# Context stage: x turned by layout from the fifth pair on, its layer norm folded into v, with deviations sent through memory

### What does this kernel compute?

```python
def _layernorm(x, axis=-1, eps=1e-05):
    m = jnp.mean(x, axis=axis, keepdims=True)
    v = jnp.var(x, axis=axis, keepdims=True)
    return (x - m) / jnp.sqrt(v + eps)

def _L0_xattn_ref(visual_features, text_features, Wv, bv, Wt, bt):
    v = jnp.einsum('bsd,hd->bsh', visual_features, Wv) + bv       # H = 128
    t = jnp.einsum('bsd,hd->bsh', text_features, Wt) + bt
    dots = jnp.einsum('bih,bjh->bij', v, t)
    vn = jnp.linalg.norm(v, axis=-1)
    tn = jnp.linalg.norm(t, axis=-1)
    denom = jnp.maximum(vn[:, :, None] * tn[:, None, :], EPS)
    return dots / denom

x = x + _L0_xattn_ref(_layernorm(x, axis=-1), ctx_768, ...)
x = x + _L0_attn_ref(_layernorm(x, axis=-1), ...)
x = x + _L0_ffn_ref(_layernorm(x, axis=-1), ...)
```

### What does the change do?

For the first four pairs (TURNED = 4) the stage stays nearly as it is. From the fifth on:

- x also comes from memory in turned layout (xT, 256 KB a pair, one more load on the same queue), and TensorE projects it raw, with weights that have their column mean taken out (wvc_s). L1194's transposes, VectorE's normalising and ScalarE's copy of the turned x fall away.
- v is then v times the token's deviation: VectorE adds the deviation times the bias, reading the product from PSUM, and ScalarE squares what VectorE has written.
- The deviations lie one token to a partition and are needed along the free dimension. ScalarE stores them to memory (1 KB a pair) at the end of its step i for pair i+3, and at the end of step i+1 loads them back, broadcast to all partitions.
- The norm of v moves on TensorE from the end of a step to the middle of the next.
- GpSimd makes two small products more for each pair; the cosine is multiplied in two halves, each with its column of 1/deviation.

All diff pieces below are cut to the core.

```diff
 # SyncE
                     need(sp, s["t_psum"], i - 3)
+                    if not isinstance(i, int) or i >= TURNED:
+                        sp.dma_start(xT_s[:, k], xT[bass.ds(i, 1)].rearrange("o p j -> (o p) j")).then_inc(ctx_in[k], 16)
                     sp.dma_start(ctx_in_sb[:, k], ctxT[bass.ds(i, 1)].rearrange("o p j -> (o p) j"))\
 # GpSimd, for pair j + 5
+                    pool.tensor_scalar(pair_vareps[:, p], pair_mv[:, p, :, 1], LN_EPS, 1.0 / LOG_SCALE, ALU.add, ALU.mult)
+                    pool.tensor_tensor(pair_rstd[:, pair], pair_vareps[:, p], mhalf[:, :].broadcast_to([P, 2]), ALU.pow)
+                    pool.tensor_tensor(pair_rvar[:, pair], pair_rstd[:, pair], pair_rstd[:, pair], ALU.mult)
+                    pool.tensor_tensor(pair_std[:, pair], pair_vareps[:, p], pair_rstd[:, pair], ALU.mult)
 # VectorE, step j: v = j + 1, b = j - 1
+                if paired(j + 5) and not opening:
+                    raw_statistics(j + 5, (k + 1) % 4, p)
+                    statistics(j + 5, p)
                 if paired(b):
                     need(dve, s["tok_sum"], b + 1)
                     for h in range(2):
                         raw = dve.bn_stats(stats[:, h, :], rows(b * 2 + h))
                     raw.then_inc(s["stats_raw"], 1)
+                if paired(v) and not (isinstance(v, int) and v < TURNED):
+                    need(dve, s["v_psum"], v + 1)
+                    need(dve, s["dots_psum"], v - 1)
+                    need(dve, std_in[p], arrivals(v - TURNED, p, 2, 16))
+                    dve.scalar_tensor_tensor(vT[:, p, :].rearrange("f (h t) -> f h t", h=2),
+                                             std_b[:, p, :].rearrange("f (t h) -> f h t", h=2), xbs_s[:, :],
+                                             bank(p, 2 * P).rearrange("f (h t) -> f h t", h=2), ALU.mult, ALU.add)\
+                        .then_inc(s["v_sbuf"], 1)
+                    dve.tensor_tensor(vnorm[:, q, :], bank(column)[:, 2 * P:2 * P + 2], pair_rvar[:, bass.ds(j * 2, 2)],
+                                      ALU.mult).then_inc(s["vnorm_sbuf"], 1)
                     need(dve, s["dots_psum"], j + 1)
 ...
-                    dve.scalar_tensor_tensor(cos[:, q, :], rnorm[:, q, :], LOG_SCALE ** 0.5, bank(3), ALU.mult, ALU.mult)\
-                        .then_inc(s["cos_sbuf"], 1)
+                    for h in range(2):
+                        c = slice(h * SC, (h + 1) * SC)
+                        made = dve.scalar_tensor_tensor(cos[:, q, c], rnorm[:, q, c], pair_rstd[:, bass.ds(j * 2 + h, 1)],
+                                                        bank(3)[:, c], ALU.mult, ALU.mult)
+                    made.then_inc(s["cos_sbuf"], 1)
 # ScalarE, step i = t; Ln and Exp of pair i - 2 stand ahead of this
-                    act.activation(vsq[:, p, :], bank(1, 2 * P), ACT.Square, bias=xbv_s)
-                    act.activation(vT[:, p, :], bank(1, 2 * P), ACT.Identity, bias=xbv_s).then_inc(s["v_sbuf"], 1)
-                if paired(n):
+                    if isinstance(t, int) and t < TURNED:
 ...
+                    else:
+                        need(act, s["v_sbuf"], t + 1)
+                        act.activation(vsq[:, p, :], vT[:, p, :], ACT.Square).then_inc(s["vsq_ok"], 1)
+                if paired(n) and isinstance(n, int) and n < TURNED:
                     need(act, s["a_xT_psum"], n + 1)
                     act.activation(pair_xnT[:, q, :], bank(0), ACT.Copy).then_inc(s["a_xT"], 1)
 ...
                     act.activation(tT[:, p, :], both, ACT.Identity, bias=xbt_s)
                     act.activation(tsq[:, p, :], both, ACT.Square, bias=xbt_s).then_inc(s["t_sbuf"], 1)
+                if paired(i + 2) and not turned(i + 2):
+                    need(act, s["std_out"], arrivals(i + 2 - TURNED, 0, 1, 16))
+                    need(act, s["v_sbuf"], i + 1)
+                    act.dma_start(std_b[:, p, :],
+                                  deviations[bass.ds(i + 2, 1)].rearrange("o p h -> o (p h)").broadcast_to([P, 2 * P]))\
+                        .then_inc(std_in[p], 16)
+                if paired(i + 3) and not turned(i + 3):
+                    need(act, s["a_std"], i + 3 - TURNED + 1)
+                    act.dma_start(deviations[bass.ds(i + 3, 1)].rearrange("o p h -> (o p) h"),
+                                  pair_std[:, bass.ds(i * 2 + 6, 2)]).then_inc(s["std_out"], 16)
 # TensorE
-                        mm = pe.matmul(bank(1, 2 * P), wv_s[:, c, :], pair_xnT[:, p, c * 2 * P:(c + 1) * 2 * P],
+                        if raw:
+                            mm = pe.matmul(bank(p, 2 * P), wvc_s[:, c, :], xT_s[:, k, c * 2 * P:(c + 1) * 2 * P],
 ...
-                if paired(n):
+                if isinstance(n, int) and 0 <= n < TURNED:
 ...
+                if paired(u) and not (isinstance(u, int) and u < TURNED):
+                    norm_of_v(u, q, q)
 ...
-                    for j in range(2):
-                        mm = pe.matmul(bank(1)[:, 2 * P + j:2 * P + j + 1], vsq[:, p, j * P:(j + 1) * P], ones[:, 0:1],
-                                       start=True, stop=True)
-                    mm.then_inc(s["vnorm_psum"], 1)
```

More of the change, by code:

```diff
@@ L42 @@
 LN_EPS, ATT_EPS, COS_EPS = 1e-5, 1e-8, 1e-8
-ZEROED, CONSTS = 8, 12
+ZEROED, CONSTS = 6, 12
+TURNED = 4
 LO, HI = 8, 28
@@ L107, in arrivals, with context_arrivals, build @@
     return (t - slot) * (each // ring) + each
-def build(nc, x, ctxT, wvT, wtT, xb, wqT, wkT, avT, woT, bq, bk, bv, bo, boc, woN, routerT, w1, w2, b1T, b2, out):
+def context_arrivals(t, slot):
+    if isinstance(t, int):
+        return 16 + 32 * (t // 4)
+    return (t - slot) * 8 + 16
+def build(nc, x, xT, ctxT, wvT, wtT, xb, wqT, wkT, avT, woT, bq, bk, bv, bo, boc, woN, routerT, w1, w2, b1T, b2, out):
     routed = nc.dram_tensor("routed", ((E + 1) * REGION, REC), F32).ap()
+    deviations = nc.dram_tensor("deviations", (NB, P, 2), F32).ap()
     ctx = ExitStack()
@@ L173, in build @@
         vT, vsq = (arena[:, 4096 + n * 2 * D:4096 + (n + 1) * 2 * D].rearrange("p (s j) -> p s j", s=2) for n in range(2))
+        std_b = arena[:, 2048:2048 + 4 * P].rearrange("p (s j) -> p s j", s=2)
+        wvc_s = arena[:, 2048 + 4 * P:2048 + 4 * P + KC * H].rearrange("p (c h) -> p c h", c=KC)
+        pair_rstd, pair_rvar, pair_std = (arena[:, 3072 + n * NT:3072 + (n + 1) * NT] for n in range(3))
         norm, rnorm, cos = (arena[:, 5120 + n * 4 * SC:5120 + (n + 1) * 4 * SC].rearrange("p (s j) -> p s j", s=2)
@@ L275, in build @@
         ctx_in = [sem(f"ctx_in{n}") for n in range(4)]
+        std_in = [sem(f"std_in{n}") for n in range(2)]
         kd_in = [sem(f"kd_in{n}") for n in range(2)]
@@ L407, in _ @@
                                pattern=[[-1, P]], channel_multiplier=1).then_inc(s["first_made"], 1)
+            for tile, value in ((pair_rstd, LOG_SCALE ** 0.5), (pair_rvar, LOG_SCALE)):
+                pool.memset(tile[:, 0:2 * TURNED], value).then_inc(s["vnorm_unit"], 1)
             def later_consts(i):
-                if i < 4:
+                if i < 2:
                     pool.memset(arena[:, i * 1024:(i + 1) * 1024], 0.0).then_inc(s["zeroed"], 1)
-                elif i < 6:
+                elif 4 <= i < 6:
                     half = 2 * NPAIR * VW
@@ L434, in context_step, with deviation @@
             def context_step(j, k):
-                n, p, q = j + 4, k % 2, k % 2
-                if paired(n):
+                p, q = k % 2, k % 2
+                def deviation(n, p):
+                    pair = bass.ds(n * 2, 2)
+                    need(pool, s["a_stats"], n + 1)
+                    need(pool, s["a_rstd"], n - 1)
+                    need(pool, s["a_std"], n - TURNED - 1)
+                    pool.tensor_scalar(pair_vareps[:, p], pair_mv[:, p, :, 1], LN_EPS, 1.0 / LOG_SCALE, ALU.add, ALU.mult)\
+                        .then_inc(s["a_vareps"], 1)
+                    need(pool, s["a_vareps"], n + 1)
+                    pool.tensor_tensor(pair_rstd[:, pair], pair_vareps[:, p], mhalf[:, :].broadcast_to([P, 2]), ALU.pow)\
+                        .then_inc(s["a_rstd"], 1)
+                    need(pool, s["a_rstd"], n + 1)
+                    pool.tensor_tensor(pair_rvar[:, pair], pair_rstd[:, pair], pair_rstd[:, pair], ALU.mult)
+                    pool.tensor_tensor(pair_std[:, pair], pair_vareps[:, p], pair_rstd[:, pair], ALU.mult)\
+                        .then_inc(s["a_std"], 1)
+                n = j + TURNED
+                if isinstance(j, int) and 0 <= n < TURNED:
                     need(pool, s["a_stats"], n + 1)
@@ L442, in context_step @@
                     need(pool, s["a_xn"], n - 1)
-                    pool.tensor_tensor(pair_rstd[:, p], pair_vareps[:, p], mhalf[:, :].broadcast_to([P, 2]), ALU.pow)\
+                    pool.tensor_tensor(open_rstd[:, p], pair_vareps[:, p], mhalf[:, :].broadcast_to([P, 2]), ALU.pow)\
                         .then_inc(s["a_rstd"], 1)
+                if isinstance(j, int) and j == 0:
```

(76 more changed lines are left out.)

77 lines of the change are left out of this document (37 added, 40 removed).

### Where does the old version spend its time?

One profiled execution on the slowest core, in us unless ns is written; L12 is line 12 of the kernel. 1 busy time (PEld: TensorE's weight loads), 2 busy tenths in 40 slices (PEclk: granted clock), 3 DMA queues, 4 the chain that ended last, 5 costly groups with the idle time before them and its releaser, 6 DMA issues.

```text
span 524.0 us, 14624 instructions
## 1 busy us (share of the span) xinstructions
PE 503.1 (96%) x4324; PEld 397.5 (76%) x4325; DVE 349.2 (67%) x1054; ACT 348.4 (66%) x837; POOL 243.4 (46%) x405
## 2 busy tenths in 40 slices
PE   7999999998999999999999999989999999999992
PEld 5555555565788888788878888768989999999992
DVE  4688666646798989898998989996653232323231
ACT  2776777667888998888888888887353434343430
POOL 3466555345334545564555556551763333232322
PEclk9999999999999999999999999999999999999997
DMA  8954446101111344334333323338567666766620
GB/s 299 356 196 152 161 157 213 51 1 32 31 33 28 94 121 115 87 104 118 95 104 106 88 77 80 85 101 260 174 208 242 199 226 189 230 184 213 190 84 10
DMA packets 45858, 71.99 MB, mean 137 GB/s; under 512 B 15904, under 2 KB 33954, under 8 KB 45808
## 3 DMA queue, kind: packets, MB, share of 16 engines
q1 hardware_dynamic: 41920, 62.29, 39.3%
q0 software_dynamic: 3456, 8.85, 4.6%
q10 hardware_dynamic: 432, 0.26, 0.2%
HBM read 54.21 MB, written 11.60 MB: 126 GB/s over the span
## 4 chain that ended last, share of the span: by engine, by line
PE 83%; DVE 4%; issue 4%; DMA 3%; POOL 1%; SPq 1%; ACT 1%; DVEq 0%; POOLq 0%; ACTq 0%
PE psum L1381 12%; PE psum L1394 12%; PE psum L1323 8%; PE psum L1273 6%; PE psum L1160 6%; PE psum L1294 5%; PE psum L1281 5%; PE psum L1241 5%; PE psum L1335 4%; PE psum L1203 3%; PE psum L1210 3%; PE psum L1172 3%; PE psum L1175 3%; PE psum L1186 3%; PE psum L1214 2%
## 5 line engine op out<-in xcount | busy, mean ns | idle before, releaser
L1381 PEld LDWEIGHTS psum<-arena,ring 128*128 128x128 f32 x640 | 77.3, 192 | 3.0 <-issue 1.2
L1381 PE MATMUL psum<-arena,ring 128*128 128x128 f32 x640 | 78.1, 275 | 0.6 <-ACT arena L1104 0.6
L1394 PE MATMUL psum<-w_s,arena 128*128 x320 | 76.0, 381 | 0.0
L1098 ACT ACTIVATE arena<-psum 128x256 f32<-128x256 f32 x40 | 15.4, 384 | 87.5 <-PE psum L1160 64.2
L923 DVE TENSOR_TENSOR arena<-psum,tok 128x256 f32<-128x256 f32 x40 | 17.0, 424 | 84.6 <-PE psum L1394 83.2
L1394 PEld LDWEIGHTS psum<-w_s,arena 128*128 128x128 f32 x320 | 57.8, 190 | 6.5
L486 POOL TENSOR_TENSOR ov<-o_n,v_s 128x256 f32<-128x256 f32 x32 | 23.5, 734 | 83.6 <-DVE o_n L690 83.6
L1070 ACT ACTIVATE arena<-kT 16x256 f32<-16x256 f32 x128 | 52.5, 410 | 1.5
L541 POOL DMA_INDIRECT out<-arena,token_of x40 | 39.9, 998 | 19.8 <-POOL token_of L533 14.1
L1104 ACT ACTIVATE arena<-psum,b_s 128x128 f32<-128x128 f32 x160 | 45.4, 374 | 3.7 <-PE psum L1381 2.2
L791 DVE TENSOR_REDUCE smax<-psum 128x16 f32<-128x1024 f32 x32 | 39.0, 1218 | 1.6 <-PE psum L1294 0.4
(11 more groups left out here) (190 smaller groups left out, 1127.5 us busy)
## 6 DMA issues: line engine op xcount, KB each, us to landing
ring<-w SPq DMA_DIRECT2D x40, 512.0 KB, 3.7
w_s<-ctxT SPq DMA_DIRECT2D x15, 768.0 KB, 4.5
w_s<-w SPq DMA_DIRECT2D x16, 448.0 KB
slot_rec<-routed SPq DMA_DIRECT2D x40, 132.0 KB, 3.3
tok<-x SPq DMA_DIRECT2D x16, 256.0 KB, 4.9
v_swap<-v_s SPq DMA_DIRECT2D x64, 64.0 KB, 2.0
arena<-kT SPq DMA_DIRECT2D x128, 16.0 KB
routed<-pad_rec SPq DMA_DIRECT2D x1, 1980.0 KB, 10.8
```

The costliest lines, as they stand in the source:

```text
L1381: mm = pe.matmul(hid_bank(p)[:, f * P:(f + 1) * P], w1_s[:, r, c * F + f * P:c * F + (f + 1) * P], xgT[:, p, c * P:(c + 1) * P], start=c = ...
L1394: mm = pe.matmul(bank(2 + q, D), hidT[:, q, f * P:(f + 1) * P], w2_s[:, bass.ds(e * (FC * D) + f * D, D)], start=f == 0, stop=f == FC - 1)
```

### How fast was the old version?

| what | us |
|---|---|
| median of 3 runs | 528.26 (526.40 to 528.56) |
| the profiled execution's own time | 525.88 |
| its span in the profile | 524.0 |
| context stage in it, from TensorE's first matmul for t to the last L1233 | 9.0 to 113.7 |

### What happened to the run time?

The kernel now needs 4.5% more time.

| kernel | median us | against the kernel before, beside it | ratio, 95% interval |
|---|---|---|---|
| with the change, 10 runs | 549.62 (546.57 to 554.67) | 526.14 | 1.0454 (1.0412 to 1.0496) |

The change makes the kernel 23.5 us slower. The profiled execution of it took 554.6 us, near the upper end of its runs, with a span of 552.9 us, so the gap between the two traces (28.9 us in span) is some 5 us larger than the gap between the medians. Ratios leave out one run in a slower state, which only the kernel with v moved ahead had (554.35 us; the median of its other three is 549.65).

A forecast was written before the change was run, and what follows sets the result against it. Prediction: TensorE bounds the context stage before; the change closes an 8.0 us loop over other engines, 1.4 us over a step: 10 x 1.4 less 1.6 is 12 us slower, giving 540 us, range 530 to 550.

The forecast's parts named there:

- TensorE bounds the stage before, and the transposes are worth 12 x 0.44 = 5.3 us.: Context stage: TensorE bounds a 6.59 us step; twelve pairs lose 0.44 us of transposes each, 5.3 us if nothing else waits.
- The change closes a loop: Context stage: the engines besides TensorE form a loop from cosine to cosine, open before because ScalarE read v from PSUM.
- The loop takes 8.0 us a step, and costs 12 us.: Context stage: 8.0 us is 1.4 more than a step before; ten steps show it, less 1.6 us slack, 12 us.
- The deviations have a step for each hop: Deviations through memory: over 6 us for each hop against landings of 4.4 us for big loads, so no wait expected.

### Why the kernel got slower, and where the prediction went wrong

**The main cause.** The change is slower by 23.5 us because three waits stand in places of the engines' own orders where they close cycles from one step of the pipeline to the next, each longer than the 6.05 to 6.6 us that TensorE needs for a step. The work itself got less: with the waits cut TensorE is busy for 495.7 us, against 503.1 before. The cycles are: in the opening, through the read of the norm of v (11.5 us a step); in the middle, from cosine to cosine through VectorE's statistics (7.06 us); and on ScalarE, from the store of the deviations through its landing to their load (8.1 us). Cut one behind the other, each kernel against the kernel before beside it, the difference goes from +23.5 us to +17.9 (the load of the deviations issued by SyncE and not by ScalarE), to +6.8 (also the norm of v of the first four pairs read at the end of VectorE's step, as before the change), to -6.3 (also v ahead of the statistics on VectorE, with the store of pad records held back, which alone moved nothing, and which the two kernels ahead of this one also issue behind the last load). So ScalarE's wait is worth 5.6 us, the late read of the norm in the opening 11.1 and the loop through VectorE 13.1 (with about 4 us of noise to either side), in this order of cutting and in no other. They hide each other: cutting the loop through VectorE alone gave nothing (550.9 against 549.6 us), as the cycle on ScalarE still took 8.1 us a round, and restoring the norm alone gave 6 us.

Step by step:

- *TensorE bounds the stage before, and the transposes are worth 12 x 0.44 = 5.3 us.* Right. With all waits cut, a step is 6.05 us where it was 6.59 (0.54 us less, 0.44 of it the transposes), and the kernel 6.3 us faster than before.
- *The change closes a loop: cosine, GpSimd's sum, statistics, v, its square, two copies of t, Ln, Exp, cosine.* Right in every link by the trace after the change, and the experiment bears it out: with that loop alone left, middle steps are 7.05 to 7.13 us and the kernel is 6.8 us over the one before; with v moved ahead of the statistics they are 6.05.
- *The loop takes 8.0 us a step, and costs 12 us.* Too long by 0.9 us. It takes 7.06 us without the other waits and 7.1 to 7.4 with them. The two DMA issues were counted at 0.35 us each on ScalarE, but the store's issue at 73.44 us runs beside the copy that starts at 73.45; and one instruction behind another on the same engine starts 0.1 us before the record of the first ends (copies of 1.10 us start 0.99 us apart). So the loop by itself costs 6.8 us against the kernel before, and not 12. In the change as it was made the loop is not even the slowest cycle of the middle, as the next point shows.
- *The deviations have a step for each hop, over 6 us against 4.4 us for a big load, so no wait comes of them.* Wrong. The stores took 4.2 to 9.6 us to land although they are only 1 KB, 7.4 in the mean of the nine in the middle, more than the step that they had. And the wait was not VectorE's, where the data are used, but ScalarE's, which must see the store landed before it may issue the load; the next store stands behind that load, and so do Ln and Exp of another pair. That makes a cycle of 8.1 us, landing and 0.7 us more, in the change; with the two VectorE orders mended it still held the mean step at 7.7 us (536.1 us for the kernel), and with the load issued by SyncE, the landings as slow as before, steps fell to 6.05 us (518.9). The prediction compared a landing time with a step and did not ask what the engine that waits does next. The Trainium skill says in "DMA: Bandwidth & Descriptors" (Anatomy of one DMA, told there for GpSimd's path) that any semaphore wait happens on the issuing sequencer before dispatch. The trace agrees for ScalarE: its load went out at 119.20 us, when the store issued at 109.58 had landed (9.6 us), and Ln, whose norms were ready, only at 120.14.
- *The first pairs stay nearly as they are.* This stands in the description of the change; the prediction's sum has no term for these pairs, and this was the step that failed most, by 11.1 us. The opening pairs still share one PSUM bank for v and its norm, so TensorE's next v waits for VectorE's read of the norm. That read was moved from the end of a step into the middle of the next, behind the sum and the statistics: for the pairs of the old path a loop of its own, 11.5 us from the cosine at 29.16 us to the next at 40.70. Pair 4 started 15.6 us late. With the read put back it started at 33.1 us, against 32.7 before the change.

The direction was forecast rightly. That the measured 549.6 us lies within the range of 530 to 550, at its very end, is luck, as it is the sum of other terms: 6.8 (loop) + 11.1 (opening) + 5.6 (ScalarE's wait) = 23.5 us, where one term of 12 was forecast.

What stays open: how far the lowered clock adds to each wait. It was granted at 0.72 in the 10 us behind TensorE's first standstill and at 0.56 in the 10 us behind the last, where matmuls took twice as long; no run kept the waits and the clock apart. Nor do the traces place all of the 13.1 us: the steps from pair 7 to pair 15 are 8.2 us longer together with the loop than without it, and the profiled execution with the loop also had a wait of 5.2 us for x and was 5 us longer than the median of its kernel.

### What carries over to other kernels?

When an instruction is moved in one engine's order, list for each consumer of its result what now stands ahead of it, for the pairs that keep the old path too. Follow each such wait round until it comes back to the same operation of the next step: the longest such loop, if it is longer than the busiest engine's own work for a step, is the step. A store that must land before its issuer goes on is such a loop too. And give a wait for a transfer to an engine with nothing urgent behind it (SyncE still issued its next loads of ctxT and x in time): moving one issue from ScalarE to SyncE, with the transfers as slow as before, turned 536.1 us into 518.9. The Trainium skill advises in "DMA: Bandwidth & Descriptors" (Rules for kernel authors) to issue a DMA early and to wait on its semaphore late. The trace agrees: with SyncE issuing the load, VectorE, which uses the data, never waited for it, though it took 6.4 us to land. These runs show besides that it matters which engine waits.

### What did the runs show of the hardware?

- A store of 1 KB, 128 rows of 8 bytes, landed in 7.9 us (median) in the middle of the stage of the kernel with SyncE's load, longer than the 5.3 us that a load of 256 KB took there. Store and broadcast load together took ctxT's landing from 4.5 to 8.1 us, though they move 129 KB a pair against 1280 KB of the loads.
- A DMA issue on ScalarE (mostly 0.34 to 0.36 us in the records) runs beside an activation of the same engine, as long as its semaphores are met. With no activation beside them, a load and a store issued one behind the other held Ln up for 0.9 us in one place (119.20 to 120.14) and 1.5 in another (66.90 to 68.41).
- The store of 1 KB that was issued 4.7 to 5.9 us behind the store of 1980 KB took 9.5 to 10.4 us to land in three kernels. The same store took 5.3 and 5.9 us in the two kernels in which the large one was held back.
- After TensorE had waited 3.0 us for the cosine, its next four matmuls took 1.98 us in place of 1.08; the granted clock of that 10 us stretch is 0.83, a mix of the full level of 2.4 GHz and the half of 1.2.
